# Hybrid attention, convolution and expert block: running sums on TensorE, logits by row halves, small instructions moved off VectorE

### What is the reference?

```python
avg = jnp.cumsum(x, axis=1) / jnp.arange(1, l + 1)[None, :, None]      # x is layer-normed
ci = avg.reshape(b, l, H, d).transpose(0, 2, 1, 3).reshape(b * H, l, d)  # H = 16 heads, d = 8
pc = ci @ W_pe + b_pe                                                  # 8 -> 2 * 31
dyn, gate = (pc[..., :K], pc[..., K:])                                 # K = 31 taps
energy = stt + jax.nn.sigmoid(gate) * dyn
w = softmax(energy); w = where(t_idx + k_idx - (K - 1) >= 0, w, 0)
for kk in range(K):
    out = out + w[:, :, kk:kk + 1] * padded[:, kk:kk + l, :]
v = conv_loc @ W_fc.T + residual                                       # then a layer norm
# experts: layer norm, logits over E = 8, top 2
ev = exp(top_v - m); top_p = ev / (sum(ev) + 1e-12)
```

### What was edited?

- The sum over tokens is a matmul: z of each tile is multiplied by a triangle followed by ones (`up_to`), four matmuls of 512, 384, 256 and 128 columns that add up in one bank; VectorE adds the carry and scales in one instruction, and keeps one column as the next carry.
- The logits of heads 0 to 7 and of heads 8 to 15 are made by rows 0 to 63 and rows 64 to 127 of the array, into two banks, dyn and gate side by side in each; tanh and gate read both banks as one tensor.
- The negated mean is made on GpSimd; the variance plus epsilon is a two-tensor instruction that reads epsilon from a tile. In the second routing 1 + e^gap is a ScalarE activation; the inverse is written where it is needed, with no copy.
- Four product buffers instead of two; the third and fourth share memory with the experts' rows.

```diff
 def moments:
-                eng.tensor_scalar(neg_mean[norm][:, :], mv[norm][:, :, 0], -1.0, None, ALU.mult)
-                eng.tensor_scalar(var_eps[norm][:, :], mv[norm][:, :, 1], scale, eps, ALU.mult, ALU.add)\
-                   .then_inc(s[f"var_{norm}"], 1)
+                if norm == "r":
+                    ins = eng.scalar_tensor_tensor(var_eps[norm][:, :], mv[norm][:, :, 1], 1.0 + LN_EPS, eps[norm][:, :],
+                                                   ALU.mult, ALU.add)
+                else:
+                    ins = eng.tensor_tensor(var_eps[norm][:, :], mv[norm][:, :, 1], eps[norm][:, :], ALU.add)
+                ins.then_inc(s[f"var_{norm}"], 1)
 def scale_shift (GpSimd):
                 eng.tensor_tensor(rstd[norm][:, :], var_eps[norm][:, :], minus_half[:, :],
                                   ALU.pow).then_inc(s["rooted"], 1)
-                roots[0] += 1
+                eng.tensor_scalar(neg_mean[norm][:, :], mv[norm][:, :, 0], -1.0, None, ALU.mult).then_inc(s["rooted"], 1)
+                roots[0] += 2
 GpSimd, start:
+            eng.memset(one[:, :], 1.0 + 1e-12)
-            eng.memset(ones_f[:, :], 1.0)
+            eng.memset(up_to[:, :], 1.0).then_inc(s["rooted"], 1)
+            eng.wait_ge(s["rooted"], 1 + SEED)
+            eng.affine_select(out=up_to[:, 0:P], in_=up_to[:, 0:P], compare_op=ALU.is_ge, fill=0.0,
+                              base=0, pattern=[[1, P]], channel_multiplier=-1)
+            for n, value in (("a", LN_EPS), ("r", LN_EPS * LN_EPS), ("z", LN_EPS), ("v", CONV_EPS)):
+                eng.memset(eps[n][:, :], value)
 def gap_exp (ScalarE):
+                if r == 0:
+                    eng.activation(e_gap[:, :], gap[:, :], ACT.Exp).then_inc(s["gap_exp"], 1)
+                else:
+                    eng.activation(e_gap[:, :], gap[:, :], ACT.Exp).then_inc(s["e_gap_late"], 1)
+                    eng.wait_ge(s["e_gap_late"], i * GPB + q + 1)
+                    eng.activation(den[:, :], e_gap[:, :], ACT.Identity, bias=one[:, 0:1]).then_inc(s["gap_exp"], 1)
 def weigh:
-                chain(eng.tensor_scalar(den[:, :], e_gap[:, :], 1.0, 1e-12, ALU.add, ALU.add))
-                chain(eng.reciprocal(prob[:, :], den[:, :]))
-                eng.tensor_copy(xf[p][:, :, WEIGHT], prob[:, :])
-                eng.tensor_tensor(xf_twin[p][:, :, WEIGHT], e_gap[:, :], prob[:, :], ALU.mult)
+                if r == 0:
+                    chain(eng.tensor_scalar(den[:, :], e_gap[:, :], 1.0, 1e-12, ALU.add, ALU.add))
+                chain(eng.reciprocal(xf[p][:, :, WEIGHT], den[:, :]))
+                eng.tensor_tensor(xf_twin[p][:, :, WEIGHT], e_gap[:, :], xf[p][:, :, WEIGHT], ALU.mult)
 def means:
-                chain(eng.tensor_tensor_scan(cum[p][:, :], ones_f[:, :], bank[7][:, :],
-                                             0.0 if q == 0 else cum[1 - p][:, GN - 1:GN], ALU.mult, ALU.add))
-                eng.tensor_tensor(ci[p][:, :], cum[p][:, :], inv_count[:, GN * q:GN * (q + 1)], ALU.mult)\
-                   .then_inc(s["ci_ready"], 1)
+                past = 0.0 if q == 0 else carry[1 - p][:, 0:1]
+                if q + 1 < GPB:
+                    chain(eng.tensor_scalar(carry[p][:, :], bank[7][:, GN - 1:GN], past, None, ALU.add))
+                eng.scalar_tensor_tensor(ci[p][:, :], bank[7][:, :], past, inv_count[:, GN * q:GN * (q + 1)],
+                                         ALU.add, ALU.mult).then_inc(s["ci_ready"], 1)
 def gate:
-                eng.scalar_tensor_tensor(gated[j][:, :, :], th[j % 2][:, :, :], 1.0,
-                                         bank[2 + j % 2][:, :].rearrange("p (h k) -> p h k", h=H),
+                eng.scalar_tensor_tensor(halves[0], halves[1], 1.0, pair[j % 2][:, :, 0:HH * KP],
                                          ALU.add, ALU.mult).then_inc(s["gated_ready"], 1)
 def product:
-                eng.wait_ge(s["prod_added"], eighth(i, q, o) - 2)
-                eng.tensor_tensor(prod[odd][:, :, :], taps[p][:, odd:D:2, g:g + GN],
+                eng.wait_ge(s["prod_added"], eighth(i, q, o) - 4)
+                eng.tensor_tensor(prod[o % 4][:, :, :], taps[p][:, odd:D:2, g:g + GN],
 def turn_z (TensorE):
-                    mm = eng.transpose(bank[7][:, P * j:P * (j + 1)], z[(i * GPB + q) % 3][:, j, :], ident[:, :])
+                    mm = eng.matmul(bank[7][:, P * j:GN], z[(i * GPB + q) % 3][:, j, :], up_to[:, 0:GN - P * j],
+                                    start=(j == 0), stop=(j == GT - 1))
 def logit (TensorE):
-                for at, w, part, name in ((0, gate_w, 1, "gate_ready"), (2, dyn_w, 0, "dyn_ready")):
-                    bk = bank[at + j % 2][:, :]
-                    eng.matmul(bk, ci[q % 2][:, P * j:P * (j + 1)], w[:, :, :].rearrange("p h k -> p (h k)"),
-                               start=True, stop=False)
-                    eng.matmul(bk, ones[:, 0:P], bpe_parts[:, part, :, :].rearrange("p h k -> p (h k)"),
-                               start=False, stop=True).then_inc(s[name], 1)
+                rows = [slice(P // 2 * n, P // 2 * (n + 1)) for n in range(2)]
+                for n in range(2):
+                    eng.matmul(pair[j % 2][:, n, :], ci[q % 2][rows[n], P * j:P * (j + 1)],
+                               logit_w[rows[n], :, :, :].rearrange("p a h k -> p (a h k)"), start=True, stop=False)
+                for n in range(2):
+                    mm = eng.matmul(pair[j % 2][:, n, :], ones[rows[n], 0:P],
+                                    bpe_parts[rows[n], :, :, :].rearrange("p a h k -> p (a h k)"), start=False, stop=True)
+                    mm.then_inc(s["logits_in"], 1)
```

More of the change, by code:

```diff
@@ L81, in hybrid_block @@
         ones = sb("ones", [P, GN], bf16)
-        ones_f = sb("ones_f", [P, GN])
+        up_to = sb("up_to", [P, GN])
         same_head = sb("same_head", [P, H])
@@ L86, in hybrid_block @@
         minus_half = sb("minus_half", [P, GT])
+        one = sb("one", [P, 1])
         iota_e = sb("iota_e", [P, E])
@@ L91, in hybrid_block @@
         wpe_sb = sb("wpe_sb", [P, 2 * K])
[L92 to L96, removed]
+        HH = H // 2
+        half_head = sb("half_head", [P, HH])
+        logit_w = sb("logit_w", [P, 2, HH, KP])
+        bpe_sb = sb("bpe_sb", [P, 2, HH, KP])
+        bpe_hi = sb("bpe_hi", [P, 2, HH, KP], bf16)
+        bpe_parts = sb("bpe_parts", [P, 2, HH, KP], bf16)
+        part_row = sb("part_row", [P, 3])
         stt_sb = sb("stt_sb", [P, H, K])
@@ L107, in hybrid_block @@
         X = sb("X", [P, NT, C])
+        eps = {n: sb(f"eps_{n}", [P, GT]) for n in "arzv"}
         stats, mv, var_eps, rstd, neg_mean, shift = (
@@ L134, in hybrid_block @@
         arena_w = sb("arena_w", [P, 4096])
+        rows_io = sb("rows_io", [P, 2 * CT * (SLOT_W + C)])
         def carve(arena):
@@ L154, in hybrid_block @@
         _, prod_two = carve(arena_w)
+        _, io_two = carve(rows_io)
+        _, prod_more = carve(rows_io)
         zeros = arena_w[:, 0:CT * C].rearrange("p (t c) -> p t c", c=C)
@@ L188, in hybrid_block @@
         den = sb("den", [P, GT])
-        prob = sb("prob", [P, GT])
         w12_sb = two("w12_sb", [P, 2 * F])
         w3_sb = two("w3_sb", [P, FT, C])
-        xb = two("xb", [P, CT, SLOT_W])
+        xb = io_two("xb", [P, CT, SLOT_W])
         send_at = two("send_at", [P, CT], u32)
-        yb = two("yb", [P, CT, C])
+        yb = io_two("yb", [P, CT, C])
         z = [sb(f"z{n}", [P, GT, C]) for n in range(3)]
-        cum = two("cum", [P, GN])
+        carry = two("carry", [P, 1])
         ci = two("ci", [P, GN])
@@ L206, in hybrid_block @@
         eT = conv_two("eT", [P, 4, GN])
-        prod = prod_two("prod", [P, 4, GN])
+        prod = prod_two("prod", [P, 4, GN]) + prod_more("prod", [P, 4, GN])
         w_inv = conv_sb("w_inv", [P, GT, H])
@@ L212, in hybrid_block @@
         v_hat = conv_sb("v_hat", [P, GT, C])
-        bank = [ctx.enter_context(nc.psum_tensor(f"bank{n}", [P, 512], fp32)) for n in range(8)]
+        pair = [ctx.enter_context(nc.psum_tensor(f"pair{n}", [P, 2, 512], fp32)) for n in range(2)]
+        bank = [t[:, n, :] for t in pair for n in range(2)]
+        bank += [ctx.enter_context(nc.psum_tensor(f"bank{n}", [P, 512], fp32)) for n in range(4, 8)]
         s = {n: sem(n) for n in (
@@ L224, in hybrid_block @@
             "var_r", "rstd_r", "xf_ready", "xf_copied", "ids_ready", "xfT_ready", "xfT_copied", "logits_ready",
-            "hits_ready", "gap_ready", "gap_exp", "pos_ready", "routed",
+            "hits_ready", "gap_ready", "gap_exp", "e_gap_late", "pos_ready", "routed",
             "w_high", "w_split", "xbT_ready", "xbT_copied", "xbT_high", "xbT_low", "g_ready", "u_ready", "silu_ready", "hid_ready",
@@ L232, in hybrid_block @@
             "var_z", "rstd_z", "z_ready", "zT_ready", "ci_ready",
-            "gate_ready", "dyn_ready", "tanh_ready", "gated_ready", "max_ready",
+            "logits_in", "tanh_ready", "gated_ready", "max_ready",
```

(63 more changed lines are left out.)

### What did one profiled run look like?

One profiled execution on the slowest core, in us unless ns is written; L12 is line 12 of the kernel. 1 busy time (PEld: TensorE's weight loads), 2 busy tenths in 40 slices (PEclk: granted clock), 3 DMA queues, 4 the chain that ended last, 5 costly groups with the idle time before them and its releaser, 6 DMA issues. The chain is left out here.

```text
span 1011.3 us, 15729 instructions
## 1 busy us (share of the span) xinstructions
PE 780.9 (77%) x5256; PEld 618.3 (61%) x5264; DVE 654.9 (65%) x1544; ACT 320.9 (32%) x688; POOL 634.8 (63%) x508
## 2 busy tenths in 40 slices
PE   4767562499999993687887878768681599999993
PEld 3656451499999993332443434334241599999993
DVE  4777776457555542589999999999872245555541
ACT  1322110244444441313423324232221344444440
POOL 5236777168777775214566777677555468777874
PEclk9977555699999997779787977888765699999997
DMA  9993121245444434540422505144103244444434
GB/s 201 222 219 91 58 66 55 69 71 96 88 85 83 84 30 87 114 94 0 105 73 60 117 14 115 37 90 98 40 26 99 64 85 85 85 83 83 85 32 104
DMA packets 106242, 85.87 MB, mean 85 GB/s; under 512 B 12544, under 2 KB 89728, under 8 KB 106112
## 3 DMA queue, kind: packets, MB, share of 16 engines
q1 hardware_dynamic: 79040, 66.02, 27.7%
q0 software_dynamic: 27136, 19.02, 14.0%
HBM read 47.72 MB, written 39.39 MB: 86 GB/s over the span
## 5 line engine op out<-in xcount | busy, mean ns | idle before, releaser
L558 POOL DMA_INDIRECT resid<-yb,send_at x160 | 251.4, 1571 | 91.9 <-DVE yb L1073 48.5
L1393 PE MATMUL bank<-xbT_hi,w_lo 128*128 128x256 f32 x640 | 195.3, 305 | 5.1 <-DVE xbT_lo L1054 4.9
L1395 PE MATMUL bank<-xbT_hi,w_hi 128*128 128x256 f32 x640 | 181.8, 284 | 0.0
L1394 PE MATMUL bank<-xbT_lo,w_hi 128*128 128x256 f32 x640 | 181.7, 284 | 0.0
L1063 DVE TENSOR_TENSOR hid<-silu_g,bank 128x512 f32<-128x512 f32 x160 | 109.9, 687 | 93.4 <-PE bank L1395 66.8
L1195 DVE TENSOR_TENSOR arena_w<-taps,arena 128x2048 f32<-128x2048 f32 x64 | 156.8, 2453 | 10.1 <-PE bank L1535 4.9
L1418 PE MATMUL bank<-w_sb,hid 128*128 128x128 f32 x1280 | 155.6, 275 | 0.0
L729 ACT ACTIVATE silu_g<-bank 128x512 f32<-128x512 f32 x160 | 94.1, 588 | 177.1 <-PE bank L1395 177.0
L1418 PEld LDWEIGHTS bank<-w_sb,hid 128*128 128x128 f32 x1280 | 149.8, 192 | 0.0
L520 POOL DMA_INDIRECT slots<-xf,scatter_at x64 | 102.4, 1600 | 59.5 <-DVE scatter_at L1046 38.2
L1393 PEld LDWEIGHTS bank<-xbT_hi,w_lo 128*128 128x128 f32 x640 | 122.9, 192 | 7.3 <-DVE xbT_lo L1054 5.7
(11 more groups left out here) (172 smaller groups left out, 1237.7 us busy)
## 6 DMA issues: line engine op xcount, KB each, us to landing
taps<-ci_pad SPq DMA_DIRECT2D x56, 257.5 KB, 5.7
slots<-arena_w SPq DMA_DIRECT2D x16, 650.0 KB, 13.0
xb<-slots SPq DMA_DIRECT2D x16, 650.0 KB, 6.7
w_sb<-w12T SPq DMA_DIRECT2D x16, 512.0 KB, 3.9
w_sb<-w3T SPq DMA_DIRECT2D x16, 256.0 KB, 4.3
resid<-X SPq DMA_DIRECT2D x16, 256.0 KB, 2.3
resid<-yb,send_at POOLq DMA_INDIRECT x160, 3.3
taps<-ci_pad SPq DMA_DIRECT2D x8, 257.0 KB, 8.0
```

What stands on the lines that cost most here:

```text
L558: eng.indirect_dma_start(resid[r], bass.IndirectOffsetOnAxis(send_at[b][:, t:t + 1], 0), yb[b][:, t, :], None, compute_op=ALU.add).then_in ...
L1393: eng.matmul(to, ws[1], xs[0], start=True, stop=False)
L1394: eng.matmul(to, ws[0], xs[1], start=False, stop=False)
L1395: return eng.matmul(to, ws[0], xs[0], start=False, stop=True)
```

### What were the times without the change?

| | before |
|---|---|
| time, median of 3 | 1013.99 us (1013.09 to 1014.88) |
| profiled execution, its own time | 1013.07 us |
| its span | 1011.3 us |
| busy: TensorE, VectorE, ScalarE, GpSimd | 780.9, 654.9, 320.9, 634.8 us |
| mean granted TensorE clock | 0.843 of full |

### Did it help?

New time over old: 1.0139, so slower.

The changed kernel takes 1026.33 us (median of 4, 1025.27 to 1033.92) where the kernel before takes 1013.84 us (median of 4) beside it: ratio 1.0139, 95% interval 1.0089 to 1.0188. It is slower by about 12.5 us. In the two profiled executions all of it arises in the convolution: both reach its first product at 428.5 us, the last division comes 14.3 us later than before, and the stages behind it give back about 2 us. Ratios and intervals here leave out executions more than 1.5% above the fastest of the same kernel: three of the ten with only row halves and product buffers kept, and one of the four with logits by all 128 rows.

What follows compares the result with a forecast made beforehand. VectorE was taken to bound the convolution: 2.6 us saved a group, 21 us for eight, plus 2 us from the stage's start and buffer waits, less 2 us given back, attention under 1 us; forecast 993 us, range 981 to 1004.

Steps and rivals of the forecast that it cites:

- 1.5 us saved in each group: Convolution, VectorE: negated means of r and v and weight copy perhaps 0.3 us, z's negated mean and denominator 1.2 us.
- VectorE is the limit, so only what leaves it counts, and the rest is a few us: Convolution of eight groups: VectorE sets the pace, so work leaving it counts in full, 2.6 us a group, 21 us.
- The scan saves 1.1 us a group: Convolution, VectorE: the 1.27 us scan goes, a one-column add of about 0.17 us stays, saving 1.1 us per group.
- Half of the odd 1.08 and 1.25 us is saved: Convolution, VectorE: z's negated mean (1.08 us) and the denominator (1.25 us) are partly waits; half counted, 1.2 us a group.
- TensorE isn't the limit, its 1280 columns for 512 cost nothing: Convolution, TensorE: triangular sums take 1280 columns for 512, but logit columns halve; only 2 us gain counted.
- One more GpSimd instruction in each chain costs little (2 us with ScalarE's and the memsets): Variance to normalized rows: one more GpSimd instruction; with one more ScalarE instruction and more memsets at the start, 2 us lost.
- The rival: Convolution: TensorE's clock falls, logits and sums take twice their time, VectorE loses 4 us a group; about 1025 us; slower 0.04.
- Row halves overlap: Convolution, TensorE: it loses half its logit columns where the two halves really overlap; L1497 costs 62.5 us there.
- The 2 us counted for the start of the stage: Convolution: 2 us gained from the start of the stage and from the few waits for a product buffer.

### Why was the prediction wrong?

**Main cause.** The loss comes from the two parts that took work off VectorE: the small instructions moved to GpSimd and ScalarE, and the sums over tokens moved to TensorE. With both put back, and only row halves and product buffers kept, the kernel took 1015.21 us, 0.998 of before (its ten executions ran from 1009.55 to 1027.13 us); with them it takes 1.0139. In the table the stretch runs from the first product to the last division of one traced execution each, in us:

| kernel | time against before | stretch | VectorE busy | VectorE idle |
|---|---|---|---|---|
| before | 1 | 325.6 | 298.8 | 26.8 |
| row halves and buffers only | 0.9981 | 327.0 | 292.8 | 34.2 |
| row halves, buffers, small instructions moved | 1.0105 | 333.2 | 295.6 | 37.6 |
| row halves, buffers, sums moved | 1.0060 | 332.5 | 285.9 | 46.6 |
| all of it: the change | 1.0139 | 339.9 | 288.6 | 51.3 |
| row halves, buffers, sums moved, two swaps in TensorE's order | 0.9920 | 320.3 | 291.0 | 29.3 |

The traced execution of the third row was 6 us under its kernel's median, so its stretch may be too short.

Set on top of row halves and buffers, the two parts together saved VectorE 4.2 us of work and made it idle 17.1 us more. The sums did save it 7 us. The small instructions saved it nothing: with them moved VectorE was busy 2.7 to 2.8 us longer, with the sums moved or not, where the prediction had counted 1.5 us saved in each group. Nearly all of the 13 us by which the stretch grew lies towards the ends of the stage, where least other work covers a group's chain: 6.9 us in the group that leads in, 1.7 in the second, 3.7 in the last, and only 0.3 in each middle group. That the loss is in waits and not in work is shown by the last row: with the small instructions back, the sums kept as matmuls, and the weight sums and the counts each placed earlier in TensorE's order, the kernel took 1007.59 us. The two swaps took it from 1.0060 to 0.9920 of before. VectorE has 2 us more work there than in the changed kernel and idles 22 us less.

Point by point:

- *VectorE is the limit, so only what leaves it counts, and the rest is a few us.* This is the step that failed: the work saved was taken as time saved, 21 us, and the new work of the other engines was put at 2 us in all. VectorE was busy 47.3 of 50 us, but the other engines' results came only just in time, so a saving has to be followed to the next wait and not multiplied by eight. A middle group (mean of four) lost 1.4 us of work, 41.0 to 39.7, and not 2.6, and gained 2.5 us of idle time: 1.3 us for the counts of the routing, 0.5 more for the denominator, 1.2 more for the rows of v, less 0.5 of waits that went. Of the net 1.1 us, 0.8 are there with only row halves and buffers changed.
- *The scan saves 1.1 us a group.* Right on VectorE: 1.27 us became 0.21, and the whole part saved 7 us in seven groups.
- *Half of the odd 1.08 and 1.25 us is saved.* Too much. For z none was: the negated mean had taken 1.53 us in middle groups, beside a GpSimd pass, and the variance plus epsilon that came in its place takes 1.53 us. For the denominator 1.25 us went and 0.53 came back in the next two-tensor instruction (0.16 to 0.69). The Trainium skill (SBUF — State Buffer, "SBUF: two separate sides") describes the port pair that VectorE and GpSimd share as "an exclusive lock, not a bandwidth split", taken also by a VectorE instruction with two SBUF inputs against a GpSimd one that reads SBUF. The trace agrees: after the change the instruction on z ends at 591.59 us and GpSimd's pass at 591.57, the one on the weights at 600.18 and 600.15. The wait moved to the next such instruction, for z whole, for the denominator in part. The products took part in it too: eight of them took 20.5 us in a middle group for 19.9 before.
- *TensorE isn't the limit, its 1280 columns for 512 cost nothing.* Wrong, because of where they stand: ahead of the routing's counts and the last product sum. At full clock the four matmuls take 2.4 us where the transposes took 0.6, at half clock 4.6 us for 1.1, and VectorE waits: 6.9 us in five groups for the counts, up to 7.0 us at the first division, and 3.9 us for the sums themselves in the group that leads in, where it had waited 0.4 us for the transposes.
- *One more GpSimd instruction in each chain costs little (2 us with ScalarE's and the memsets).* Mis-sized. It took 0.22 to 1.83 us, and its follower stalled behind VectorE's product as well. From the variance to the last row of z the chain grew from 6.3 to 8.5 us in the first group, and from the variance to the first row for the router from 4.7 to 6.9 us in the last, where nothing covers it. With the small instructions back the kernel took 1021.40 us, 1.0060 of before (1.0026 to 1.0094), and the gain lay mostly in these two places: the first division came 4.4 us earlier, and the last group was 3.6 us shorter. The wait for the denominator was not cured by that: it grew from 6.7 to 15.2 us, 5.2 of them in one group, so ScalarE's extra instruction is not what causes it.
- *The rival: a lower clock, through less work on TensorE, costs 4 us a group and gives 1025 us.* That its time came out is luck; the mechanism was half right. The granted clock of a middle group hardly changed (0.82 to 0.81), but the place did. The logits of three tiles now end early, TensorE idles 4.5 us for the fourth, and the 16 weight sums behind it run at 0.50 in 7.0 us for 3.6. With these sums moved into the gap, that alone, the kernel took 1021.77 us, 1.0078 of before (1.0047 to 1.0108). The same low clock with only row halves and buffers changed cost the middle groups 0.8 us each (44.3 for 43.4) and was made up at the start, so it is no main cause by itself. That it lengthens chains that the other two parts had lengthened already is our reading of the traces, not tested apart. The Trainium skill (TensorE: Matmul & The Clock Gate, "Why this matters for your kernels") warns of idle gaps between bursts of matmuls as what drops the rate. At the first division the rows agree: idle 3.54 us, and the sums over tokens took 4.09 us; idle 2.60 us, and they took 2.40. They do not everywhere: with the weight sums moved, the sums over tokens took 4.58 us at 0.52 behind a gap of 0.41 us.
- *Row halves overlap.* Right: one tile's logits and biases take 1.5 us (1.13 and 0.38) where they took 2.9. The 2 us counted for the start of the stage came with row halves and buffers only (first product at 426.2 us for 428.5), not in the changed kernel (428.5). Putting all 128 rows back made the kernel no faster, 1033.42 us.

How the 12.5 us divide between the two parts stays open within limits. Added to row halves and buffers, the small instructions cost 1.2% and the sums 0.8%; taken from the changed kernel, they give back 0.8% and 0.3%. The intervals part the first of these from no effect clearly and the second just; at the third they touch, and at the last they overlap. Within the small instructions, negated mean and denominator weren't tried apart, and the four product buffers were never put back alone.

### What carries over to other kernels?

When one engine is 95% busy in an interleaved pipeline, don't count the work moved off it as time saved. If the engine that takes it is in a chain that comes back, add the new instruction's time to that chain first, and look at the first and last group, where nothing covers it. When a step gets faster, look for what its engine then waits for, and put independent work that is ready into that gap. Put work whose result others wait for ahead of work that can be late: two such swaps took a kernel here from 1.0060 to 0.9920 of the one before. A long small instruction is a wait in disguise: find out for what, since it moves to the next instruction that needs the same thing.

### What did the runs show of the hardware?

- A 128x4 instruction took 1.53 us on VectorE as a tensor-scalar beside a GpSimd pass, and its two-tensor successor took the same 1.53 us in the same place; in the other direction, GpSimd's 128x4 `pow` took 2.98 to 3.06 us when a VectorE product had started just before it and 1.01 to 1.07 when none was running. Which instruction pays depends on the order: with row halves and buffers only, GpSimd's pass stood behind a product and took 2.95 us for 1.07, and z's negated mean took 0.38 us for 1.53.
- Two fp32 logit matmuls of 64 rows each took 1.13 us together, where two of 128 rows took 1.12 and 1.02 us one after the other.
- TensorE's granted clock was 0.50 to 0.58 behind idle stretches of 3.0 to 5.4 us, and still 1.00 behind one of 2.60 us. Behind the weight sums, when they had been moved ahead of the logits, one tile's logits took 2.08 us for 1.13 with a gap of only 0.78 us, and the later sums over tokens ran at 0.52. Those are the readings here, no rule. Sixteen fp32 matmuls with 16 columns in groups of four took 3.64 and 7.01 us at the two levels.
